# Gate-weight sums moved into the value stage, probabilities scaled in halves, Wo turned in three portions

### Which function is being tuned?

```python
# attention, on layernorm(x); H = 16 heads, K = 128
q_hk = (hidden_q @ Wq.T).reshape(b, s, H, K)
q_big = einsum('bshk,hkq->bshq', q_hk, w_kc_q)
q_r = einsum('bshq,hqr->bhsr', q_big, W_qr)
k_r = einsum('bld,hdr->bhlr', kv_rope, W_kr)
attn = softmax(einsum('bhsr,bhlr->bhsl', q_r, k_r))
ctx_c = einsum('bhsl,bld->bhsd', attn, kv_rope)
out = einsum('bhsd,hkd->bshk', ctx_c, w_kc_kv).reshape(b, s, H * K) @ Wo.T
# feed-forward, on layernorm(x + tanh(g_x) * out)
def bit_linear(x, w, b):
    x_dq = integers of -128..127 by the row's largest value, scaled back
    gamma_w = max(mean(|w|), 1e-5)          # one number for a whole matrix
    w_dq = clip(round(w / gamma_w), -1, 1) * gamma_w
    return x_dq @ w_dq.T + b
y = bit_linear(silu(bit_linear(x, gate)) * bit_linear(x, val), out)
```

### What does the change do?

All eight gate units are loaded and summed in the value stage. Their addresses are the second quarters of the eight stretches of VA, so that those over Wq are loaded as its heads are used up. ACT sums four whole units, one in each pair j of 0 to 3; DVE sums the other four as eight halves, two in each of these pairs. The high part of pair 4 waits for all 12 sums, now ahead of its first half. The sums in the tiles then cover the two other matrices only (NS 10 to 8). The high parts of the first two x tiles go from ACT to POOL. POOL scales the probabilities in two halves of eight heads with a signal each, and ACT makes the high part of turned tiles in two halves. PE turns the first two heads of Wo in three portions, after h of 1, 2 and 4. One of the first loads goes from the SP queue to ACT's.

```diff
-NS = 2 + 2 * TB
+NS = 2 * TB
-        first_units = [vaf[:, 9216 + 2048 * u:10240 + 2048 * u] for u in range(NG)]
+        first_units = [vaf[:, 1024 + 2048 * u:2048 + 2048 * u] for u in (4, 5, 6, 7, 0, 1, 2, 3)]
...
             for i in range(NL):
-                sp.dma_start(wckv_sb[:, h, :], ...).then_inc(l_wckv[i], 16)
                 if i:
+                    sp.dma_start(wckv_sb[:, h, :], ...).then_inc(l_wckv[i], 16)
...
-            for u in range(NG):
+            for u in range(NU):
+                if u >= NG:
+                    sp.wait_ge(g_done, 8 * (u - NG + 1))
                 sp.dma_start(first_units[u]..., gw_u[u]).then_inc(l_gs[u], 16)
...
 pool attend
-                pool.tensor_tensor(p, p, rsum..., ALU.mult).then_inc(a_prob, 1)
+                for half in range(2):
+                    heads = slice(8 * half, 8 * half + 8)
+                    pool.tensor_tensor(p[:, heads, :], p[:, heads, :], rsum[:, s, heads]..., ALU.mult).then_inc(a_prob, 1)
...
+            for t in range(2):
+                pool.wait_ge(a_xn, t + 1)
+                if t:
+                    pool.wait_ge(l_xn, 16)
+                pool.tensor_copy(early_parts[:, 0, :], xn).then_inc(a_xTh, 1)
...
 act queue
+            act.dma_start(wckv_sb[:, h, :], ...).then_inc(l_wckv[0], 16)
...
 v_high_part
-                if j == NG and f == 1:
-                    act.wait_ge(s_gs, 3 * NG // 2)
+                if j == NG:
+                    act.wait_ge(s_gs, 3 * NG)
...
 act value stage
-                if j in (0, 2):
-                    u = j // 2
+                if j < NG:
+                    u = (0, 1, 4, 5)[j]
                     act.wait_ge(l_gs[u], 16)
                     act.activation(first_units[u], first_units[u], ACT.Abs, accum_out=...).then_inc(s_gs, 1)
-                if j in (1, 3):
-                    x_part(j // 2)
...
 prob_high
-                    act.activation(prob_parts(t)[:, 0, :], prob[:, s, :], ACT.Copy).then_inc(a_pTh, 2)
+                    for half in range(2):
+                        act.wait_ge(a_prob, 2 * t + half + 1)
+                        columns = slice(512 * half, 512 * half + 512)
+                        act.activation(prob_parts(t)[:, 0, columns], prob[:, s, columns], ACT.Copy).then_inc(a_pTh, 1)
...
 pe
-                if h in (2, 4):
+                if h in (1, 2, 4):
                     for e in range(2):
-                        turn_wo(e, (range(DM - 1), (DM - 1,))[h // 4])
+                        turn_wo(e, (range(2), (2,), (3,))[h // 2])
...
 dve value stage
                 if j < 2:
                     stats(j, j)
+                if j < NG:
+                    half_sum(2 * j)
                 v_low_part(j, 1)
                 if j in (0, 2):
                     norm(j // 2, j // 2)
                 if j in (1, 3):
                     x_part_low(j // 2)
                 if j < NG:
-                    half_sum(j)
+                    half_sum(2 * j + 1)
```

More of the change, by code:

```diff
@@ L158, in build @@
         rsum = sb("rsum", [P, 2, H], F32)
-        wsum = sb("wsum", [P, NM, NU + NG // 2], F32)
+        wsum = sb("wsum", [P, NM, 3 * NG], F32)
         gam = sb("gam", [P, 4, NM], F32)
@@ L214, in build @@
         u_sum, u_gsum, u_gam = sem("u_sum"), sem("u_gsum"), sem("u_gam")
-        l_gs, s_gs = [sem(f"l_gs{u}") for u in range(NG)], sem("s_gs")
+        l_gs, s_gs = [sem(f"l_gs{u}") for u in range(NU)], sem("s_gs")
         l_xn = sem("l_xn")
@@ L261, in sum_source @@
         def sum_source(t):
-            return (GATE, t + 2) if t < 2 else (MATS[(t - 2) // TB + 1], (t - 2) % TB)
+            return MATS[t // TB + 1], t % TB
         def sum_columns(m):
-            return NU + NG // 2 if m == GATE else NU
+            return 3 * NG if m == GATE else NU
         def v_bank(j, f):
@@ L292, in _ @@
                 h = slice(2 * FIRST[i], 2 * FIRST[i + 1])
-                sp.dma_start(wckv_sb[:, h, :], Wckv[h].rearrange("h k d -> k h d")).then_inc(l_wckv[i], 16)
                 if i:
+                    sp.dma_start(wckv_sb[:, h, :], Wckv[h].rearrange("h k d -> k h d")).then_inc(l_wckv[i], 16)
                     sp.dma_start(wkr_sb[:, h, :], Wkr[h].rearrange("h d r -> d h r")).then_inc(l_wkr[i], 16)
@@ L472, in attend @@
                 p = prob[:, s, :].rearrange("p (h l) -> p h l", h=H)
-                pool.tensor_tensor(p, p, rsum[:, s, :].unsqueeze(2).to_broadcast((P, H, L)), ALU.mult).then_inc(a_prob, 1)
+                for half in range(2):
+                    heads = slice(8 * half, 8 * half + 8)
+                    pool.tensor_tensor(p[:, heads, :], p[:, heads, :],
+                                       rsum[:, s, heads].unsqueeze(2).to_broadcast((P, H // 2, L)), ALU.mult).then_inc(a_prob, 1)
             def rstd2(t, s):
@@ L537, in _ @@
             act.dma_start(cos_sb, cos_t[0:P]).then_inc(l_cos, 16)
+            act.dma_start(wckv_sb[:, h, :], Wckv[h].rearrange("h k d -> k h d")).then_inc(l_wckv[0], 16)
             act.dma_start(wkr_sb[:, h, :], Wkr[h].rearrange("h d r -> d h r")).then_inc(l_wkr[0], 16)
@@ L614, in x_part @@
                 act.wait_ge(a_xn, t + 1)
-                if t == 1 or t > 3:
-                    act.wait_ge(l_xn, 16 * (t if t == 1 else t - 1))
-                act.activation((x_parts if t > 2 else early_parts)[:, 0, :], xn, ACT.Copy).then_inc(a_xTh, 1)
+                if t > 3:
+                    act.wait_ge(l_xn, 16 * (t - 1))
+                act.activation(x_parts[:, 0, :], xn, ACT.Copy).then_inc(a_xTh, 1)
             wo_copy(2)
@@ L626, in _ @@
                 v_high_part(j, 1)
-                if j in (0, 2):
-                    u = j // 2
+                if j < NG:
+                    u = (0, 1, 4, 5)[j]
                     act.wait_ge(l_gs[u], 16)
-                    act.activation(first_units[u], first_units[u], ACT.Abs, accum_out=wsum[:, GATE, u:u + 1]).then_inc(s_gs, 1)
-                if j in (1, 3):
-                    x_part(j // 2)
+                    act.activation(first_units[u], first_units[u], ACT.Abs, accum_out=wsum[:, GATE, j:j + 1]).then_inc(s_gs, 1)
             def prob_high(t, s):
                 if t in TURNED:
-                    act.wait_ge(a_prob, t + 1)
                     if t in (2, NT - 2) or TB < t - 1 < NM * TB - 1 and t - 2 in TURNED:
                         act.wait_ge(l_p[s], 32 * turned_count(t - 2))
-                    act.activation(prob_parts(t)[:, 0, :], prob[:, s, :], ACT.Copy).then_inc(a_pTh, 2)
+                    for half in range(2):
+                        act.wait_ge(a_prob, 2 * t + half + 1)
+                        columns = slice(512 * half, 512 * half + 512)
+                        act.activation(prob_parts(t)[:, 0, columns], prob[:, s, columns], ACT.Copy).then_inc(a_pTh, 1)
                     return
@@ L651, in unit_sum @@
                 m, n = sum_source(t)
-                k = 2 * n + i + sum_columns(m) - NU
+                k = 2 * n + i
                 act.wait_ge(l_us[i], 16 * (t + 1))
@@ L970, in turn_prob @@
             def turn_prob(t, s):
-                pe.wait_ge(a_prob, t + 1)
+                pe.wait_ge(a_prob, 2 * t + 2)
                 for i in range(2):
@@ L999, in sum_units @@
             def sum_units(b):
-                pe.wait_ge(u_sum, 4 + 2 * TB * b)
                 if b:
+                    pe.wait_ge(u_sum, 2 * TB * b)
                     pe.wait_ge(u_gam, b)
                 else:
-                    pe.wait_ge(s_gs, 3 * NG // 2)
+                    pe.wait_ge(s_gs, 3 * NG)
                 n = sum_columns(MATS[b])
@@ L1379, in half_sum @@
             def half_sum(n):
-                u, half = NG // 2 + n // 2, slice(512 * (n % 2), 512 * (n % 2) + 512)
+                u, half = (2, 3, 6, 7)[n // 2], slice(512 * (n % 2), 512 * (n % 2) + 512)
                 dve.wait_ge(l_gs[u], 16)
-                dve.tensor_reduce(wsum[:, GATE, NG // 2 + n:NG // 2 + n + 1], first_units[u][:, half], X, ALU.add,
+                dve.tensor_reduce(wsum[:, GATE, NG + n:NG + n + 1], first_units[u][:, half], X, ALU.add,
                                   apply_absolute_value=True).then_inc(s_gs, 1)
```

### What does the profiler show before the change?

How to read it: one execution, slowest core, us unless ns; L and a number is a source line. 1 busy time by engine, 2 the same in 40 slices (tenths; PEclk the granted TensorE clock), 3 DMA queues, 4 the chain that set the end, 5 groups by cost and what they waited for, 6 DMA issues and landing times.

```text
span 467.4 us, 7040 instructions
## 1 busy us (share of the span) xinstructions
PE 454.8 (97%) x2284; PEld 222.1 (48%) x2298; DVE 390.4 (84%) x725; ACT 296.4 (63%) x419; POOL 127.5 (27%) x199
## 2 busy tenths in 40 slices
PE   7998999999999999999999999999999999999996
PEld 6776784334444444544434444444444444444442
DVE  2378797768968999999898988999998988888784
ACT  3666997875666888886777546544554555555441
POOL 0000000003222222223233312435444444443510
PEclk9999999999999999999999999999999999999999
DMA  8999300258799999979999953353454443333434
GB/s 261 335 389 408 115 1 1 54 172 269 194 250 245 258 321 245 264 161 200 242 214 228 253 138 60 60 71 73 94 103 92 89 88 81 81 81 83 104 69 113
DMA packets 135166, 76.68 MB, mean 164 GB/s; under 512 B 110944, under 2 KB 117600, under 8 KB 134624
## 3 DMA queue, kind: packets, MB, share of 16 engines
q1 hardware_dynamic: 134448, 76.04, 64.4%
q10 hardware_dynamic: 688, 0.26, 0.2%
HBM read 45.61 MB, written 4.19 MB: 107 GB/s over the span
## 4 chain that ended last, share of the span: by engine, by line
PE 71%; DVE 12%; DMA 5%; ACT 4%; SPq 3%; issue 2%; POOL 1%; DVEq 0%; ACTq 0%; POOLq 0%
PE B L1059 18%; PE B L995 16%; PE B L965 12%; PE B L1084 8%; PE B L940 4%; PE B L909 2%; DVE VA L1413 2%; DVE hm L1419 2%; PE B L849 2%; ACT GA L581 2%; PE B L1051 2%; DMA RA<-RA 2%; DMA RA<-GA 1%; PE B L839 1%; SPq L358 1%
## 5 line engine op out<-in xcount | busy, mean ns | idle before, releaser
L1059 PE MATMUL B<-GA,RA 128*128 128x512 bf16 x512 | 116.2, 380 | 0.0
L995 PE MATMUL B<-VA,RA 128*128 128x512 f16 x384 | 85.5, 379 | 2.4 <-DMA RA<-GA 1.7
L965 PE MATMUL B<-GA,RA 128*128 128x512 f16 x384 | 86.1, 379 | 0.3 <-DVE RA L1333 0.3
L1059 PEld LDWEIGHTS B<-GA,RA 128*128 128x128 bf16 x512 | 47.5, 98 | 59.9 <-issue 7.0
L773 ACT ACTIVATE GA<-B,unscale 128x512 f32<-128x512 f32 x64 | 42.9, 685 | 28.6 <-PE B L1059 27.5
L995 PEld LDWEIGHTS B<-VA,RA 128*128 128x128 f16 x384 | 37.1, 98 | 47.8 <-issue 3.5
L965 PEld LDWEIGHTS B<-GA,RA 128*128 128x128 f16 x384 | 37.4, 98 | 46.4 <-issue 2.7
L473 POOL TENSOR_TENSOR RA<-RA,rsum 128x1024 f32<-128x1024 f32 x16 | 34.9, 2179 | 88.0 <-DVE rsum L1351 88.0
L1084 PE MATMUL B<-VA 128*128 128x512 bf16 x242 | 56.8, 379 | 1.2 <-DMA VA<-VA 0.5
L1413 DVE SCALAR_TENSOR_TENSOR VA<-B,unscale,GA 128x512 f32<-128x512 f32 x64 | 46.8, 747 | 11.6 <-PE B L1059 9.0
L1084 PEld LDWEIGHTS B<-VA 128*128 128x128 bf16 x256 | 25.0, 98 | 31.0 <-issue 1.0
(11 more groups left out here) (140 smaller groups left out, 669.9 us busy)
## 6 DMA issues: line engine op xcount, KB each, us to landing
RA<-L_ffn_out_w SPq DMA_DIRECT2D x16, 512.0 KB, 4.5
RA<-L_ffn_val_w SPq DMA_DIRECT2D x16, 512.0 KB, 4.8
RA<-L_ffn_gate_w SPq DMA_DIRECT2D x12, 512.0 KB, 4.1
VA<-L_xattn_Wq SPq DMA_DIRECT2D x4, 1024.0 KB, 11.5
XA<-L_xattn_Wo SPq DMA_DIRECT2D x4, 1024.0 KB, 14.2
XA<-x SPq DMA_DIRECT2D x4, 1024.0 KB, 8.0
out<-XA SPq DMA_DIRECT2D x16, 256.0 KB, 2.2
VA<-L_ffn_gate_w SPq DMA_DIRECT2D x4, 512.0 KB, 16.1
```

The costliest lines, as they stand in the source:

```text
L965: mm = pe.matmul(B01[:, half, :], xnT[:, s, xp, m, :], GA[:, gp, m, b, 512 * half:512 * half + 512], start=(n == 0), stop=(n == 3 * DM - 1))
L995: mm = pe.matmul(B45[s][:, :], probT[:, s, pp, j, :], VA[:, b, vp, j, :], start=(j == 0 and n == 0), stop=(j == NJ - 1 and n == 2))
L1059: mm = pe.matmul(bank, xqT[:, s, m, :], w[:, c // 2, 2 * (c % 2):2 * (c % 2) + 2, :, m, :], start=(first and m == 0), stop=(not first and ...
```

### What were the times without the change?

| what | value |
|---|---|
| median of 3 runs | 468.7 us (468.14 to 470.06) |
| the profiled execution, its own time | 469.21 us |
| its span | 467.4 us |
| PE busy | 454.8 us, 97% |
| DVE busy | 390.4 us, 84% |
| ACT busy | 296.4 us, 63% |
| POOL busy | 127.5 us, 27% |
| granted TensorE clock | 1.00 |

### What did the forecast say?

PE, busy for 97% of the span, was taken as the bound, so only its waits count. Value stage +2.2, start -0.4 and turned parts -0.3 took 468.7 to 470.2 us, range 467.6 to 472.2.

### Faster or slower?

About level: a run takes 0.3% more time than it did.

| what | before | after |
|---|---|---|
| median of 20 runs | 468.09 us (467.26 to 470.06) | 469.42 us (467.98 to 470.77) |
| ratio | | 1.003, 95% interval 1.0019 to 1.0041 |
| the profiled execution, its own time | 469.21 us | 469.16 us |
| its span | 467.4 us | 467.4 us |
| PE, DVE, ACT, POOL busy | 454.8, 390.4, 296.4, 127.5 us | 455.2, 385.6, 295.0, 134.5 us |

The change makes the kernel 1.3 us slower. So the two traces are not simply subtracted.

The account below looks back on a forecast made before the run.

Parts of the forecast that it names:

- The added half sums push a low part back in pair 1: +0.9 us.: Value stage, pair 1: DVE has no idle time, so the low part slips 0.7 to 1.1 us and PE with it.
- The high part of pair 4 waits for the last half sum: +1.3 us.: Value stage, pair 4: ACT's high part starts 1.7 us later, less 0.3 us slack of PE: +1.3 us.
- a slack of PE of 0.3 us: Value stage, pair 4: spare time of PE taken off the 1.7 us delay of the high part.
- One load fewer in front at the start: -0.4 us.: Kernel start: one load fewer ahead of the pair 1 queries, whose wait was 0.5 us: -0.4 us.
- Less waiting for turned parts in the tiles: -0.3 us.: Tiles: halved probabilities and lighter traffic shorten mixing's 1.7 us of waits for turned parts by only 0.3 us.
- a stock of 1.7 us at tiles 9 and 10: Tiles: the 1.7 us for which mixing waits on turned parts, which the forecast took as time that could shrink.
- The way to the other side: DVE absorbs the half sums (stage loses about 0.5 us), tile waits vanish (-2.2 us): 467.0 us; no separate chance given.
- Wo's portions only move PE work: 0.: Turning of Wo's heads: portions only move PE work inside a stretch where ACT has no idle time: 0 us.

Follow-up runs that it names:

- the fifth: The kernel before without the loads and sums of tiles 8 and 9, the val mean taken over half the weights: 468.79 us, ratio 1.0007 (0.9985 to 1.0029).
- the kernel with the early wait alone: The kernel before, with pair 4's first high part waiting for all six gate sums made in the stage: 469.10 us, ratio 1.0018 (0.9999 to 1.0037).

### Why the time rose by 1.3 us, and which steps of the forecast held

The forecast was 470.2 us from 468.7, a rise of 1.5 us; measured was a rise of 1.3 us, from 468.09 to 469.42 us (ratio 1.003, 1.0019 to 1.0041). The direction and the main cause held. That the sum came so close is in part luck, as its terms were off to both sides: the value stage was put 0.45 us too dear, the start had the wrong sign and was 0.7 us or more too cheap, and a gain of 0.27 us had been put at nothing.

The main cause is the value stage, the one where ACT and DVE split each bank that PE fills: ACT writes a high part, DVE a low part. From its first value matmul to the first scores it took 30.58 us before and 32.33 us after, 1.75 us more, and each figure repeats to 0.02 us in the other kernels with the same form of the stage. Most of it is one wait. The gate sums read space that pair 4 writes over, so ACT's first high part of pair 4 waits for all twelve of them, and the last is made by DVE at the end of pair 3. That last sum reads space of a low part, so the high part waits for it without need. ACT idles for 1.57 us and PE, through high part and low part, for 1.65. With that wait split, so that the high part waits only for the units that lie where it writes, the stage fell to 31.24 us and PE's wait to 0.54 us. With only the condition on the wait put into the kernel before, the stage rose by 1.34 us and the time by 0.9 us (ratio 1.0018, 0.9999 to 1.0037). Splitting the wait and putting the first value-side load back on its old queue together brought the kernel to 467.78 us (0.9991, 0.9972 to 1.001), back to the level of before; splitting alone gave 468.69 us (1.002, 0.9997 to 1.0044). So the times show that these two together are the cost. That the wait is the larger of the two is read from the traces (a stage 1.09 us shorter without it, against 0.3 to 0.6 us for the load, below); the times of these kernels are too wide to rank them.

Point by point:

- "The added half sums push a low part back in pair 1: +0.9 us." The mechanism is there: DVE had no pause from 82.64 to 86.89 us, and PE stood 0.35 us for its low part. But the size was off. By the start of the values for pair 3 the stage had lost 0.42 us, and at pair 4's second half (94.45 us against 93.89, less the 0.39 us by which it began later) only 0.17 us was left. The 0.25 us that came back is time that PE had lost before at pair 4's first half: the 16 matmuls around it took 3.90 us then and 3.65 us now. The forecast took the delay of DVE as a delay of PE, and never let it be made up.
- "The high part of pair 4 waits for the last half sum: +1.3 us." It was PE's wait of 1.65 us, and 1.58 us of the stage's lengthening (1.75 less 0.17). The forecast's 1.3 was 1.7 less a slack of PE of 0.3 us. PE had no such slack: its 16 matmuls at 93.89 us took 3.94 us, where 16 without a wait take 3.65. What came off was another span, the 0.47 us for which the finished high part had lain ready (from 94.09 to 94.56 us) while DVE made that same half sum. So the 1.34 us that this wait cost in the kernel before agree with the forecast's figure, but not with its reason. The other 0.24 us came from DVE's added work: the last half sum began 0.80 us later than before (94.77 against 93.97), the values of pair 4's second half only 0.56 us later. The two terms together were forecast at 2.2 us and came to 1.75.
- "One load fewer in front at the start: -0.4 us." The step failed in sign. The issue of the pair 1 queries did come 0.5 us earlier, but the moved load then landed late: 6.3, 6.6 and 6.7 us after its issue in the three kernels that have it on ACT's queue, 3.9 to 5.4 us in the five that have it on SP's. PE waited for it 1.0, 1.8 and 1.1 us in the three; in the five no wait of PE for it is listed, but 0.4 to 1.3 us for the queries' load. The first latent product started at 9.71, 9.96 and 10.07 us in the three and at 9.05, 9.10, 9.47 and 9.54 us in four of the five, 0.6 us later by the means; the fifth, at 10.77 us, had slower matmuls in its first 12 us, and with it the difference is 0.3 us. A cost of a few tenths is likely, its size is open. The Trainium skill, page "DMA: Bandwidth & Descriptors", section "Issuing engines are not separate DMA queues", says that transfers started from different engines run on the same 16 DMA engines and interleave, and that a second issuer saves only the time to start them. The trace agrees with it: 0.5 us of issue saved, and the queries' data landed at 7.8 to 8.2 us, no earlier than with the load on SP's queue (7.5 to 8.1 us).
- "Less waiting for turned parts in the tiles: -0.3 us." This was not shown. The second mix waited 0.74 and 0.72 us in the two profiled executions of the kernel before and 0.32 us in that of after, 0.4 us less. But the same wait was 0 and 0.81 us in the two other kernels that have the probabilities as before, 0.33 and 1.34 us in the two others that have them in halves, and 0 in the changed kernel with them in one piece. What the forecast had as a stock of 1.7 us at tiles 9 and 10 wasn't one: those waits were 1.69 us in the first execution and none in the second, and leaving out the loads and sums of tiles 8 and 9 changed nothing that can be measured (1.0007, 0.9985 to 1.0029). The way to the other side that the forecast named, a time of 467.0 us with all these waits gone, had nothing of that size to take.
- "Wo's portions only move PE work: 0." Their stretch came out 0.27 us shorter. From the latent product to the first value matmul the two executions of before took 62.74 and 62.73 us, the kernel with the early wait alone 62.75 us, the kernel after 62.47 us, and three further kernels with the portions 62.46 to 62.50 us. (The kernel with the slower first matmuls took 63.09 us.) After the second head PE stood idle for 0.8 us; the four transposes of the first portion now fill half of that. No run has the portions alone, so this is read from the rows. The timeline of the second execution of before, and then of the kernel after (matmuls on PE):

```profile
44.26 1.97 PE L909 MATMUL B<-RA,VA 128*128 128x256 f32 x8 [0.81 <-DVE GA L1192]
46.06 0.82 PE L896 MATMUL B<-ident,XA 128*128 128x128 f32 x6
```

```profile
43.45 0.60 PE L907 MATMUL B<-ident,XA 128*128 128x128 f32 x4
44.43 1.97 PE L920 MATMUL B<-RA,VA 128*128 128x256 f32 x8 [0.38 <-DVE GA L1203]
46.23 0.38 PE L907 MATMUL B<-ident,XA 128*128 128x128 f32 x2
```

- The probabilities in halves are neither cause nor cure: in one piece again the kernel took 469.95 us (1.0042, 1.0014 to 1.007), not less than with them (469.42 us).

The terms as read from the traces are +1.75 for the stage, +0.3 to 0.6 for the start and -0.27 for Wo's portions, together 1.8 to 2.1 us, against 1.33 us in the medians. The 0.4 us of shorter waits at the second mix would bring this to 1.4 to 1.7 us, but they lie within the scatter. What is not settled is how much of a delay that arises in the value stage the tiles take back in the mean: with the early wait alone a stage 1.34 us longer made 0.9 us, but the interval (0 to 1.7 us) allows all of it and nothing.

### What carries over to other kernels?

When one semaphore counts the work of two engines on many buffers, a wait for its full count waits for the slowest piece of the busier engine, needed or not; count by engine and wait for the pieces that lie under the write. Work that is moved to the "idle" time of an engine is to be placed against the deadline of its last piece, not against the engine's share of busy time: DVE was idle for 5.2 of 23 us in this stage (23 less 17.78) before the change, and PE then stood 1.65 us behind the half sum that came last. And before a wait on a transfer is counted as something to win, profile a second execution: here 1.7 us of such waits were in one and not in the other.

### What was not expected of the hardware?

The landing of transfers varies from one execution to the next by as much as this change is worth. In the kernel before, the waits for turned parts came to 2.4 us once and 0.7 us once, with the same program; the 128 KB load of the first value-side weights landed 3.9 us after its issue once and 5.4 us once, and the first latent product started at 9.05 and at 9.54 us. The value stage repeats far better: it took 30.58 us in all three executions with the stage as before, and 32.33 and 32.35 us in the two with the change's form of it. And the same 128 KB load issued at nearly the same time (1.74 us on ACT's queue against 1.64 us on SP's) landed at 8.0 to 8.4 us in three kernels instead of 5.5 to 7.0 us in five. The queue is not the only difference between them: a 384 KB load is now issued ahead of it instead of behind it, and no run separates the two.
